# Tables and feature sums of a graph network: weights loaded a stage earlier, self edges between the blocks, zeroing on GpSimd, and a comparison row in PSUM

### What does this kernel compute?

```python
x = _layernorm(x + L0(x, edge_index, edge_attr_64, ...))      # x1: the first layer's output
# second layer, L1
mean = jnp.mean(feat, axis=0); var = jnp.var(feat, axis=0)
h = (feat - mean) * jax.lax.rsqrt(var + EPS) * gamma + beta
feat_in = h @ W_in + b_in
feat_out = h @ W_out + b_out
a_in = jax.ops.segment_sum(feat_in[src] * iw[:, None], dst, num_segments=N)
a_out = jax.ops.segment_sum(feat_out[dst] * ow[:, None], src, num_segments=N)
...
x = _layernorm(x + L1(...))
```

### What was edited?

The weights, biases, gamma and beta of the tables are loaded on the queue of the network stage, into tensors that live through both stages. The tables' loop is unrolled; the statistics come first, the 14 batches of self edges stand behind every third block from the fifth, and the missed edges are worked out beside the last blocks. `x1` is stored ahead of the two weight tables of the missed edges; GpSimd zeroes half of `acc` once that store has landed. In the feature stage a copy of the row 0 to 127 is put in PSUM, and the left comparisons read it from there. What is computed is the same.

```diff
@@ gnn_kernel
-        node_network(nc, a, dram, t)
-        with nc.sbuf_tensor("rec_at_sb", [P, NCH, 2, RW], U8) as t["rec_at"], \
...
+        with nc.sbuf_tensor("w_io", [P, CC, 2 * C], F32) as t["w_io"], \
+                nc.sbuf_tensor("b_io", [P, 2 * C], F32) as t["b_io"], \
...
+                nc.semaphore("tab_loaded") as t["tab_loaded"]:
+            node_network(nc, a, dram, t)
...
@@ node_network, sync
             sp.dma_start(bn_b[:], row(a["bn_b"])).then_inc(loaded_later, 16)
+            sp.dma_start(t["w_io"][:, :, 0:C], a["W_in"].rearrange("(c p) n -> p c n", p=P)).then_inc(t["tab_loaded"], 16)
+            sp.dma_start(t["w_io"][:, :, C:2 * C], a["W_out"].rearrange("(c p) n -> p c n", p=P)).then_inc(t["tab_loaded"], 16)
+            sp.dma_start(t["b_io"][:, 0:C], row(a["b_in"])).then_inc(t["tab_loaded"], 16)
+            sp.dma_start(t["b_io"][:, C:2 * C], row(a["b_out"])).then_inc(t["tab_loaded"], 16)
+            sp.dma_start(t["gamma"][:], a["gamma"]).then_inc(t["tab_loaded"], 16)
+            sp.dma_start(t["beta"][:], a["beta"]).then_inc(t["tab_loaded"], 16)
@@ -1277,100 +1289,87 @@
 
 
     acc, iota, rank, rec_at, rec_ow = t["acc"], t["iota"], t["rank"], t["rec_at"], t["rec_ow"]
+    w_io, bias, gamma, beta = t["w_io"], t["b_io"], t["gamma"], t["beta"]
     miss, LB = t["miss_count"], 4
     with ExitStack() as s:
         n = Names(nc, "tab", s)
-        w_io = n.sb("w_io", [P, CC, 2 * C])
-        bias = n.sb("bias", [P, 2 * C])
-        gamma, beta = n.sb("gamma", [P, CC]), n.sb("beta", [P, CC])
         mv = n.sb("mv", [P, CC, 2])
         scale, shift = n.sb("scale", [P, CC]), n.sb("shift", [P, CC])
         B = 4
-        assert NB % B == 1
         h_t = n.sb("h_t", [P, B, CC, P])
         feat = n.sb("feat", [P, B, 2 * C])
         ow_in, ow_miss = n.sb("ow_in", [P, TILES]), n.sb("ow_miss", [P, TILES])
+        rest = n.sb("rest", [P, TILES])
         none = n.sb("none", [P, 1])
         ones = n.sb("ones", [P, 1])
         loops = n.sb("loops", [P, 2, LB, P])
-        loop_ow = n.sb("loop_ow", [P, NCH, NB])
+        loop_hot = n.sb("loop_hot", [P, 2, LB, NB])
+        loop_ow = n.sb("loop_ow", [P, 2, LB, NB])
         ps = n.ps("ps", [P, B, 2 * C])
         ps_self = n.ps("ps_self", [P, 512])
         ps_none = n.ps("ps_none", [P, 512])
-        loaded, x1_saved, dve, stats_done = n.sem("loaded"), n.sem("x1_saved"), n.sem("dve"), n.sem("stats_done")
-        rec_loaded = n.sem("rec_loaded")
-        ow_loaded, miss_ready, miss_stored = n.sem("ow_loaded"), n.sem("miss_ready"), n.sem("miss_stored")
+        x1_saved, dve, stats_done = n.sem("x1_saved"), n.sem("dve"), n.sem("stats_done")
+        ow_loaded, miss_ready = n.sem("ow_loaded"), n.sem("miss_ready")
         loops_ready, loops_summed = n.sem("loops_ready"), n.sem("loops_summed")
         none_ready, none_summed = n.sem("none_ready"), n.sem("none_summed")
         h_ready, summed, feat_ready = n.sem("h_ready"), n.sem("summed"), n.sem("feat_ready")
-        var_ready, std_ready = n.sem("var_ready"), n.sem("std_ready")
+        var_ready, std_ready, zeroed = n.sem("var_ready"), n.sem("std_ready"), n.sem("zeroed")
+        rec_loaded = n.sem("rec_loaded")
         stored = [n.sem(f"stored{k}") for k in range(B)]
         block = s.enter_context(nc.Block())
-        LD = 6
+
         batches = [(c, min(LB, NCH - c)) for c in range(0, NCH, LB)]
-
-        def blocks(eng, body):
-
-
-            for k in range(B):
-                body(k, k, 0)
-            with eng.Fori(1, NB // B) as i:
-                for k in range(B):
-                    body(i * B + k, k, i)
-            body(NB - 1, 0, NB // B)
+        batch_after = {3 * q + 4: q for q in range(len(batches))}
+        assert max(batch_after) < NB - 5
 
         @block.sync
         def _(sp):
-            sp.dma_start(w_io[:, :, 0:C], a["W_in"].rearrange("(c p) n -> p c n", p=P)).then_inc(loaded, 16)
-            sp.dma_start(w_io[:, :, C:2 * C], a["W_out"].rearrange("(c p) n -> p c n", p=P)).then_inc(loaded, 16)
-            sp.dma_start(bias[:, 0:C], row(a["b_in"])).then_inc(loaded, 16)
-            sp.dma_start(bias[:, C:2 * C], row(a["b_out"])).then_inc(loaded, 16)
-            sp.dma_start(gamma[:], a["gamma"]).then_inc(loaded, 16)
-            sp.dma_start(beta[:], a["beta"]).then_inc(loaded, 16)
             sp.dma_start(rec_at[:].rearrange("p c f s -> p (c f s)"), dram["rec_at"]).then_inc(rec_loaded, 16)
             sp.dma_start(rec_ow[:].rearrange("p c s -> p (c s)"), dram["rec_ow"]).then_inc(rec_loaded, 16)
+            sp.dma_start(dram["x1"].rearrange("p (b c) -> p b c", c=C), acc[:, :, 0:C]).then_inc(x1_saved, 16)
             sp.dma_start(ow_in[:], dram["ow_in"]).then_inc(ow_loaded, 16)
             sp.dma_start(ow_miss[:], dram["ow_out"]).then_inc(ow_loaded, 16)
-            sp.dma_start(dram["x1"].rearrange("p (b c) -> p b c", c=C), acc[:, :, 0:C]).then_inc(x1_saved, 16)
-
-            def store(b, k, i):
+            for b in range(NB):
+                k = b % B
                 sp.wait_ge(h_ready, b + 1)
-                sp.dma_start(dram["hT"][:, bass.ds(b * C, C)], h_t[:, k].rearrange("p c n -> p (c n)")
+                sp.dma_start(dram["hT"][:, b * C:(b + 1) * C], h_t[:, k].rearrange("p c n -> p (c n)")
                              ).then_inc(stored[k], 16)
                 sp.wait_ge(feat_ready, b + 1)
                 for part, name in enumerate(("feat_in", "feat_out")):
-                    sp.dma_start(dram[name].rearrange("(b p) c -> p b c", p=P)[:, bass.ds(b, 1), :]
-                                 .rearrange("p b c -> p (b c)"), feat[:, k, part * C:(part + 1) * C]
+                    sp.dma_start(dram[name][b * P:(b + 1) * P, :], feat[:, k, part * C:(part + 1) * C]
                                  ).then_inc(stored[k], 16)
-
-            blocks(sp, store)
             sp.wait_ge(miss_ready, 1)
-            sp.dma_start(dram["ow_miss"], ow_miss[:]).then_inc(miss_stored, 16)
+            sp.dma_start(dram["ow_miss"], ow_miss[:]).then_inc(stored[B - 1], 16)
             for k in range(B):
-                sp.wait_ge(stored[k], (NB // B + (k == 0)) * 48)
+                sp.wait_ge(stored[k], (NB // B + (k < NB % B)) * 48 + (16 if k == B - 1 else 0))
             sp.wait_ge(x1_saved, 16)
-            sp.wait_ge(miss_stored, 16)
+
+        @block.gpsimd
+        def _(pool):
+            pool.wait_ge(x1_saved, 16)
+            nc.gpsimd.memset(acc[:, :, 0:C], 0.0).then_inc(zeroed, 1)
+            pool.wait_ge(zeroed, 1)
 
         @block.tensor
         def _(pe):
-            for q, (c, size) in enumerate(batches):
-                pe.wait_ge(loops_ready, q + 1)
-                for k in range(size):
-                    mm = nc.tensor.matmul(ps_self[:, 0:NB], loops[:, q % 2, k, :], loop_ow[:, c + k, :],
-                                          start=c + k == 0, stop=c + k == NCH - 1)
-                mm.then_inc(loops_summed, 1)
+            pe.wait_ge(t["tab_loaded"], 16 * 6)
+            for b in range(NB):
+                pe.wait_ge(h_ready, b + 1)
+                if b >= B:
+                    pe.wait_ge(feat_ready, b - B + 1)
+                for c in range(CC):
+                    mm = nc.tensor.matmul(ps[:, b % B, :], h_t[:, b % B, c, :], w_io[:, c, :], start=c == 0, stop=c == CC - 1)
+                mm.then_inc(summed, 1)
+                if b in batch_after:
+                    q = batch_after[b]
+                    c, size = batches[q]
+                    pe.wait_ge(loops_ready, q + 1)
+                    for k in range(size):
+                        mm = nc.tensor.matmul(ps_self[:, 0:NB], loops[:, q % 2, k, :], loop_ow[:, q % 2, k, :],
+                                              start=c + k == 0, stop=c + k == NCH - 1)
+                    mm.then_inc(loops_summed, 1)
             pe.wait_ge(none_ready, 1)
             nc.tensor.matmul(ps_none[0:1, 0:1], ones[:], none[:], start=True, stop=True).then_inc(none_summed, 1)
-            pe.wait_ge(loaded, 16 * LD)
-
-            def multiply(b, k, i):
-                pe.wait_ge(h_ready, b + 1)
-
-                for c in range(CC):
-                    mm = nc.tensor.matmul(ps[:, k, :], h_t[:, k, c, :], w_io[:, c, :], start=c == 0, stop=c == CC - 1)
-                mm.then_inc(summed, 1)
-
-            blocks(pe, multiply)
 
         @block.scalar
         def _(act):
@@ -1381,71 +1380,71 @@
         def _(v):
             chain = Chain(v, dve)
             then = chain.then
+            for c in range(CC):
+                v.bn_stats(t["stats"][:, c, NB - 1, :], acc[:, NB - 1, C + c * P:C + c * P + LAST]).then_inc(stats_done, 1)
             v.memset(ones[:], 1.0)
-            v.wait_ge(rec_loaded, 32)
-            then(v.tensor_tensor(loop_ow[:], t["iota_buckets"][:, 0:NB].unsqueeze(1).to_broadcast([P, NCH, NB]),
-                                 rec_at[:, :, 1, SELF:SELF + 1].to_broadcast([P, NCH, NB]), ALU.is_equal))
```

(121 more changed lines are left out.)

### What does the profiler show before the change?

How to read it: one execution, slowest core, us unless ns; L and a number is a source line. 1 busy time by engine, 2 the same in 40 slices (tenths; PEclk the granted TensorE clock), 3 DMA queues, 4 the chain that set the end, 5 groups by cost and what they waited for, 6 DMA issues and landing times. The chain is left out here.

```text
span 6470.9 us, 109928 instructions
## 1 busy us (share of the span) xinstructions
PE 5768.2 (89%) x27431; PEld 3498.1 (54%) x27431; DVE 4652.0 (72%) x9581; ACT 2939.7 (45%) x6585; POOL 3418.1 (53%) x3252
## 2 busy tenths in 40 slices
PE   1888888888888879999999779999999999999989
PEld 0444444444444445555555446666666666666644
DVE  7888888888888844555455567778787777778645
ACT  2666666666666633333333024444444444444322
POOL 1777777777777710000000057777777777777400
PEclk9999999999999989999999889999999999999999
DMA  6888888888888830000000456566565656656522
GB/s 218 272 273 274 273 272 276 272 275 272 272 274 271 271 102 5 6 5 5 6 5 5 144 183 182 166 185 185 174 184 172 184 169 185 185 168 187 141 78 65
DMA packets 610111, 1106.49 MB, mean 171 GB/s; under 512 B 114307, under 2 KB 387910, under 8 KB 609478
## 3 DMA queue, kind: packets, MB, share of 16 engines
q0 software_dynamic: 207360, 637.22, 32.7%
q1 hardware_dynamic: 342278, 346.09, 16.6%
q10 hardware_dynamic: 60096, 119.04, 5.7%
HBM read 942.97 MB, written 159.03 MB: 170 GB/s over the span
## 5 line engine op out<-in xcount | busy, mean ns | idle before, releaser
L1554 POOL DMA_INDIRECT sum_rows<-feat_in,sum_index x1620 | 1753.9, 1083 | 2033.9 <-DMA sum_index<-in_src 1480.9
L565 POOL DMA_INDIRECT sum_terms<-x_plus_b,sum_index x1620 | 1662.5, 1026 | 500.0 <-issue 420.5
L1581 PE MATMUL sum_ps_out<-sum_part,sum_near 128*128 128x512 f32 (+1 forms) x2808 | 1265.0, 574 | 45.0 <-ACT sum_part L1662 31.9
L603 PE MATMUL sum_ps<-sum_terms,sum_hot 128*128 128x512 f32 x3240 | 1001.8, 432 | 133.3 <-DVE sum_terms L777 64.6
L1654 ACT ACTIVATE sum_high<-sum_rows,sum_iw 128x256 fp32r<-128x256 f32 x1620 | 681.9, 496 | 854.8 <-DMA sum_rows<-feat_in,sum_index 818.6
L1704 DVE SCALAR_TENSOR_TENSOR sum_rows<-sum_rows,sum_iw,sum_high 128x256 fp32r<-128x256 f32 x1620 | 672.5, 481 | 450.8 <-ACT sum_high L1654 449.9
L673 ACT ACTIVATE sum_terms<-sum_ps_h 128x512 fp32r<-128x512 f32 x812 | 484.1, 596 | 752.4 <-PE sum_ps_h L588 752.3
L1571 PEld LDWEIGHTS sum_ps_part<-sum_right,sum_left 128*128 128x128 f32 x5292 | 681.2, 194 | 256.9 <-issue 149.2
L603 PEld LDWEIGHTS sum_ps<-sum_terms,sum_hot 128*128 128x128 f32 x3240 | 571.5, 194 | 440.3 <-DVE sum_terms L777 232.2
L1571 PE MATMUL sum_ps_part<-sum_right,sum_left 128*128 128x128 f32 x5292 | 724.8, 279 | 87.2 <-DVE sum_right L1717 86.7
L777 DVE SCALAR_TENSOR_TENSOR sum_terms<-sum_ps_h,sum_terms 128x512 fp32r<-128x512 f32 x812 | 553.8, 688 | 334.0 <-ACT sum_terms L673 321.2
(11 more groups left out here) (227 smaller groups left out, 7000.3 us busy)
## 6 DMA issues: line engine op xcount, KB each, us to landing
hot<-sum_hot SPq DMA_DIRECT2D x162, 640.0 KB, 6.2
sum_hot<-hot ACTq DMA_DIRECT2D x324, 320.0 KB
sum_near<-feat_out SPq DMA_DIRECT2D x702, 128.0 KB, 2.8
sum_attr<-in_edge_attr SPq DMA_DIRECT2D x324, 160.0 KB, 4.8
sum_terms<-x_plus_b,sum_index POOLq DMA_INDIRECT x1620, 4.6
sum_rows<-feat_in,sum_index POOLq DMA_INDIRECT x1620
acc<-in_x ACTq DMA_DIRECT2D x7, 896.0 KB, 12.7
x_plus_b<-prep_high SPq DMA_DIRECT2D x7, 896.0 KB, 4.4
```

Source lines behind the costliest of these rows:

```text
L565: pool.indirect_dma_start(out=terms[:, r, j, 0, :, :].rearrange("p h c -> p (h c)"), out_offset=None, in_=dram["x_plus_b2"], in_offset=bas ...
L603: mm = nc.tensor.matmul(ps[:], hot[:, (u // THIRD_PAIRS) % 2, 2 * (u % THIRD_PAIRS) + j, :], terms[:, r, j, :, half, :].bitcast(F32R), sta ...
L1554: pool.indirect_dma_start(out=rows[:, r, j, :], out_offset=None, in_=dram["feat_in"], in_offset=bass.IndirectOffsetOnAxis(ap=index[:, g // ...
L1581: mm = nc.tensor.matmul(ps_out[:, k, 0:size, :].rearrange("p j n -> p (j n)"), near[:, c % WIN, k * P:(k + 1) * P], part[:, c % 2, 0:size, ...
```

### What were the times without the change?

| | before |
|---|---|
| median of 3 runs | 6,469.2 us (6,466.7 to 6,470.06) |
| profiled execution | 6,472.72 us, span 6,470.9 us |
| TensorE busy | 5,768.2 us (89%) |
| VectorE busy | 4,652.0 us (72%) |
| ScalarE busy | 2,939.7 us (45%) |
| GpSimd busy | 3,418.1 us (53%) |
| tables stage | about 3,611 to 3,765 us of the span |
| feature stage, gathers | 3,769.6 to 6,077 us of the span |
| TensorE busy from 5,100 to 5,600 us | 477.86 us, granted clock 0.99 |
| DMA from 3,600 to 3,640 us | 251 GB/s |
| DMA from 3,662 to 3,770 us | 199 GB/s |

### Did it help?

Run time went down by 1.6%.

| | before | after |
|---|---|---|
| median of 4 runs each, same chip | 6,469.63 us (6,466.7 to 6,476.26) | 6,365.58 us (6,364.62 to 6,376.5) |
| ratio after to before | | 0.984, 95% interval 0.9825 to 0.9859 |
| span of the profiled execution | 6,470.9 us | 6,374.7 us |
| tables stage, first VectorE instruction to the first left comparison | 158.6 us | 159.8 us |
| feature stage, first left comparison to the last gather's end | 2,307.1 us | 2,203.7 us |

The change takes 104 us off, 1.6%. The two traces put 103 us of it into the feature stage; the tables stage is no shorter. The profiled execution after has 5 us more in the stages ahead of the network, which the change doesn't touch (the network's first product starts at 2,335.5 us instead of 2,330.3 us), so the two spans differ by 96 us only.

A forecast was written before the change was run, and what follows sets the result against it. GpSimd's gathers were taken to pace the feature stage, with TensorE the next limit. 95 us from the feature stage and about 12 us from the tables, together 107 us, gave 6,362 us; range 6,300 to 6,425 us.

The forecast's parts named there:

- gathers no longer held up by a two-operand comparison: Feature stage: left comparisons with two SBUF operands delay GpSimd's gathers, 0.14 us each, about 220 us over 1,620 gathers.
- two thirds of some 220 us, 150 us: Feature stage: left comparisons' share of the lost gather time, as the subtracting products still read two SBUF operands.
- let 95 us through: Feature stage: of 150 us freed from gathers, 95 us reach the time, TensorE being the next limit.
- 12 us were forecast: Tables stage: gain of about 12 us, from 17 + 13 - 18.
- The work ahead of the block loop: Tables stage: 51 us ahead of the loop shrink to about 5, of which only about 17 us stay.
- 35 had been said: Tables stage: the fifth block waits for the first one's buffer behind x1's store and record loads, some 35 us.
- The batches: Tables loop: the fourteen batches of self edges add about 1 us each.
- Zeroing on GpSimd: Tables stage: zeroing the accumulator costs 10.5 us plus 2.6 us of issue, counted as 13 us gained.
- 17 + 13 - 18: Tables stage: 17 us from the earlier loop, 13 from zeroing, less 18 for batches and missed edges; about 12 us.
- 4 of the missed edges: Tables loop: the missed edges add about 4 us.

### Why was the prediction right, and where a term was wrong?

**The main cause: gathers no longer held up by a two-operand comparison.** The prediction said that GpSimd's gathers pace the feature stage and that the left comparisons, with both operands in SBUF, hold up those that start beside them. It held. With nothing changed but the comparison row's place, from SBUF to PSUM, the kernel took 6,371.9 us against 6,486.9 us of the kernel before on the same chip, ratio 0.982; with everything changed but that place the ratio was 0.9997. And with the row back in SBUF but the other operand in PSUM it took 6,370.8 us, the gathers' mean staying at 990 ns instead of 1,083. The comparison is not faster for it, 0.69 us with the row in PSUM and 0.68 in SBUF. Only the gathers beside it are faster: those that began while it ran took 1.22 us on average before and 0.95 us with either operand in PSUM. The Trainium skill, SBUF — State Buffer, section "Who interferes with whom", says that a VectorE instruction with two SBUF inputs contends with a GpSimd instruction that reads SBUF. The traces agree, with the gather as that instruction, since its row numbers (`sum_index`) lie in SBUF: a gather that met such a comparison ended 0.82 us after it, and one that met the new form took its usual 0.95 us.

**How much of the lost time the left comparisons held.** The prediction gave them two thirds of some 220 us, 150 us. The gathers' busy time fell from 1,753.9 to 1,612.6 us, 141 us. The share had been given without a working, and the trace bears it out: from 4,100 to 5,900 us of the kernel before, gathers that began beside a left comparison took 104 us more than at 0.945 us each, those beside the subtractions in place 60 us more. The subtractions still read two SBUF operands and still delay some gathers (51 us in the same stretch of the changed kernel), so the mean of 995 ns is above the median of 946.

**How much of it reaches the time.** The prediction let 95 us through, because TensorE was busy 478 of 500 us and would be the next limit; how 95 follows from that it did not say. The stage lost 103 us, from 2,307.1 to 2,203.7. The other 38 us are in GpSimd's idle time: issue gaps of 487.4 instead of 471.6 us, and waits for TensorE of 103.6 instead of 81.3. TensorE is the next limit only in part. With half of its products of the gathered rows left out, this stage of the changed kernel was 32 us shorter and that of the kernel before 8; in the changed kernel the issue gaps fell back to 474.8 us and the waits for TensorE to 78.3. But the gathers and their issue gaps alone still fill 2,100 of the 2,204 us, so GpSimd goes on pacing the stage.

**The tables: 12 us were forecast, and there were none.** The stage went from 158.6 to 159.8 us, so this term was wrong. Its parts:

- The work ahead of the block loop fell from 51 to 4.7 us, as forecast, and the loop then stood at its fifth block behind the store of x1, as forecast: the fifth block began 31.8 us into the stage, 35 had been said. Not foreseen was that the block's own operations took 4.93 us instead of 0.59, because they met GpSimd's zeroing: in all five traces of kernels that zero there, they begin 5.8 to 6.5 us into it and end 0.14 to 0.15 us after it.
- The batches were the mis-sized term. The prediction had 1 us for each, about what TensorE multiplies (1.09 us a batch). It left out the 0.85 us a batch in which TensorE stands and waits for VectorE to make the comparisons, since VectorE, with 1.28 us of work in a block of 1.72, had no room for 1.4 us more in one block. With thirteen of fourteen batches left out the stage was 26 us shorter, 2.0 us a batch.
- Zeroing on GpSimd took 13 us off VectorE's end of the stage, as forecast. But that time had covered the last stores: the next stage's first comparison now comes 9.8 us after the last table operation, and came 5.6 us after the zeroing.

The forecast was 17 + 13 - 18. What the traces show is some 22 us from the earlier loop and 13 from the zeroing, against 28 of the batches, 4 of the missed edges (11.0 us for the last four blocks instead of 6.9) and 4 of the later opening: nothing is left. The 22 are the 24 us by which the fifth block's h was ready earlier (36.7 instead of 60.4 us into the stage), less some 2 lost in the next blocks. TensorE ran those (3,648 to 3,662 us) at a granted clock of 0.51, near its lower level of 1.2 GHz, after 18 us in which it was busy for 1.65, where the loop behind them has 1.00; the 2 us may lie there, which no run separated.

**Was the total luck?** In part. The forecast of 6,362 us lies 4 us from the measured 6,365.6. The feature stage gave 8 us more than its 95, the tables 13 us less than their 12, and the two misses cancel for the most part. The place of the gain and its cause were not luck; that the 95 came so close was in part, as no working stood behind it.

### What carries over to other kernels?

Where GpSimd's gathers pace a stage, look at the mean of one against its median (here 1,083 against 948 ns), and in the timeline at what VectorE runs beside the long ones; if that reads two operands from SBUF, put one of them in PSUM, even where VectorE's own time stays the same. Work spread "between" the blocks of a loop is free only if each engine in its chain has slack in those very blocks: add up what the next engine waits for, and not only what it computes (here 0.85 us of waiting beside 1.09 us of products). Work taken off the start of a stage is given back where a large store stands ahead of the buffers that the loop needs again.

### What did the runs show of the hardware that was not expected?

- GpSimd's zeroing of 128x12544 values (10.55 us) held up VectorE's two scale-and-shift operations on 128x128 f32, which read one SBUF tensor, until its end: 4.93 us instead of 0.59. In the four other traces where the two met they took 4.18 to 4.78 us (4.59 us in the kernel with only the tables changed). The Trainium skill, SBUF — State Buffer, section "Who interferes with whom", has this kind of operation in a two-port form, which contends with GpSimd. The hold-up agrees with it, though no run here shows the form itself. The block's other operation, which reads PSUM and SBUF, was not put beside the zeroing here.
- TensorE's busy share of 96 to 98% in the changed kernel's feature stage overstated what its work cost there: with some 190 us of products left out, by the estimate of 0.12 us each, the stage shrank by 32 us only.
